# Making all projections of a token tile when its rows are there, in a fused mixer, text, attention and feed-forward kernel

## The diff under test

The projections of both halves (queries and keys) and the values of tiles 0 and 1 are made in one place, ahead of the stacks; the values of those tiles go to other banks. GpSimd sets the zeros and ones of V at the start, ahead of the gather of the embeddings. GpSimd adds the residual input of tile 1 (`biased_input(1)`) ahead of the two gates of tile 1. ScalarE's queue issues the mixer weights ahead of the tokens. ScalarE splits the second half right after the key stack of pair 0.

```diff
--- before.py
+++ after.py
@@ -47,7 +47,7 @@
 
 
 BY_TENSOR = (0, 1, 3, 5)
-FIRST = {1: [("W", 0, 0), ("W", 0, 1), ("W", 1, 0), ("W", 1, 1)], 6: [("F", 2, 0)], 7: [("V", 1, 0)]}
+FIRST = {6: [("F", 2, 0)], 7: [("V", 1, 0)]}
 BETWEEN = {1: [("Q", 3, 0)], 2: [("Q", 5, 0)],
            3: [("W", 2, 0)], 5: [("V", 0, 1), ("V", 0, 2)], 7: [("V", 1, 1), ("V", 1, 2)]}
 AFTER = {1: [("K", 3, 0)], 2: [("K", 5, 0)], 3: [("W", 2, 1)], 4: [("V", 0, 0)]}
@@ -65,8 +65,7 @@
     return units + AFTER.get(i, [])
 
 
-UNITS = [("P", 1, 0), ("Q", 0, 0), ("K", 0, 0), ("Q", 1, 0), ("K", 1, 0), ("M", 0, 0), ("M", 0, 1), ("M", 1, 0),
-         ("P", 1, 1), ("P", 1, 2)]
+UNITS = [("Q", 0, 0), ("K", 0, 0), ("Q", 1, 0), ("K", 1, 0), ("M", 0, 0), ("M", 0, 1), ("M", 1, 0)]
 UNITS += [u for i in range(1, HPAIRS) for u in _step(i)]
 UNITS += [("T", 6, 0), ("X", 7, 0), ("T", 6, 1), ("V", 2, 0), ("T", 7, 0), ("V", 2, 1), ("T", 7, 1), ("V", 2, 2),
           ("R", 0, 1), ("V", 3, 0), ("V", 3, 1), ("V", 3, 2), ("R", 0, 0)]
@@ -75,8 +74,6 @@
 
 def place(unit):
     kind, pr, f = unit
-    if kind == "P":
-        return (0, 3)[pr]
     if kind == "M":
         return 1 if f else (0, 2)[pr % 2]
     return (2, 0)[(pr + f + (pr == HPAIRS - 1)) % 2]
@@ -186,7 +183,7 @@
 
         PAIRS = [ctx.enter_context(nc.psum_tensor(f"banks{i}", [P, 1024], f32)) for i in range(4)]
         bank = [PAIRS[i // 2][:, 512 * (i % 2):512 * (i % 2) + 512] for i in range(8)]
-        VALUES = (bank[0][:, 0:MODEL], bank[1][:, 0:MODEL], bank[7][:, 0:MODEL])
+        VALUES = (bank[2][:, 0:MODEL], bank[4][:, 0:MODEL], bank[7][:, 0:MODEL])
         RES = (bank[2][:, 0:MODEL], bank[5][:, 0:MODEL], bank[6][:, 0:MODEL])
 
         def stack_bank(u):
@@ -291,6 +288,11 @@
 
             g.memset(nhalf[:, :], -0.5)
             g.memset(half[:, :], 0.5).then_inc(s["consts_ready"], 1)
+            g.memset(V[:, :, :, :], 0.0).then_inc(s["zeros_ready"], 1)
+            pool.wait_ge(s["zeros_ready"], 1)
+            for b in range(2):
+                g.memset(V.rearrange("p t (c b j) w -> p t c b j w", b=2, j=4)[:, :, :, b, :, HD * (1 - b)], 1.0) \
+                    .then_inc(s["zeros_ready"], 1)
             pool.wait_ge(s["loaded_tok"], 16)
             g.indirect_dma_start(emb_sb[:, :], None, emb, bass.IndirectOffsetOnAxis(tok_sb[:, 0:1], 0)) \
                 .then_inc(s["gathered"], 16)
@@ -319,9 +321,9 @@
             pool.wait_ge(s["sg_ready"], 1)
             gate(0, 0)
             gate(0, 1)
+            biased_input(1)
             gate(1, 0)
             gate(1, 1)
-            biased_input(1)
             inverse_root("mix", 0, 1, ve_m, rs_m)
             pool.dma_start(wgu_sb[:, :, :, :], wgu).then_inc(s["loaded_ffw"], 16)
             pool.wait_ge(s["text_step"], 2)
@@ -331,11 +333,6 @@
             pool.dma_start(wd_sb[:, :, :], wd).then_inc(s["loaded_ffw"], 16)
             for t in range(3):
                 inverse_root("att", t, t + 1, ve_a, rs_a)
-            g.memset(V[:, :, :, :], 0.0).then_inc(s["zeros_ready"], 1)
-            pool.wait_ge(s["zeros_ready"], 1)
-            for b in range(2):
-                g.memset(V.rearrange("p t (c b j) w -> p t c b j w", b=2, j=4)[:, :, :, b, :, HD * (1 - b)], 1.0) \
-                    .then_inc(s["zeros_ready"], 1)
 
             def split_max(pr):
 
@@ -375,8 +372,8 @@
         def _(act):
             a = nc.scalar
 
+            act.dma_start(wkvq_sb[:, :], wkvq).then_inc(s["loaded_wkvq"], 16)
             act.dma_start(tok_sb[:, :], tokens).then_inc(s["loaded_tok"], 16)
-            act.dma_start(wkvq_sb[:, :], wkvq).then_inc(s["loaded_wkvq"], 16)
             act.dma_start(wb_sb[:, :, :], wbt).then_inc(s["loaded_wb"], 16)
             a.activation(wake[0:1, :], ones[0:1, 0:1], ACT.Exp).then_inc(s["ew_ready"], 1)
             act.wait_ge(s["loaded_wkvq"], 16)
@@ -422,12 +419,6 @@
                 a.activation(text[:, k, 1, :], src, ACT.Copy, scale=srec[:, k:k + 1]).then_inc(s["text_act"], 1)
 
 
-            for n in range(2):
-                t0, rows = TILES[n]
-                act.wait_ge(s["xt_tr"], n + 1)
-                a.copy(xlnT[:, :, t0:t0 + rows], XT[n][:, 0:CH * P].rearrange("p (c w) -> p c w", c=CH)[:, :, 0:rows]) \
-                    .then_inc(s["xt_copied"], 1)
-
             def high_halves(pr):
 
                 for qk, dst in enumerate((q_hi, k_hi)):
@@ -452,16 +443,24 @@
                                   VALUES[t][0:rows, :].rearrange("p (c b j d) -> p c b j d", b=2, j=4, d=HD)[:, :, b])
                 last.then_inc(s["v_ready"], 1)
 
+            for n in range(2):
+                t0, rows = TILES[n]
+                act.wait_ge(s["xt_tr"], n + 1)
+                a.copy(xlnT[:, :, t0:t0 + rows], XT[n][:, 0:CH * P].rearrange("p (c w) -> p c w", c=CH)[:, :, 0:rows]) \
+                    .then_inc(s["xt_copied"], 1)
+
+            act.wait_ge(s["zeros_ready"], 3)
+            value_copies(0)
             high_halves(0)
-            act.wait_ge(s["zeros_ready"], 3)
+            value_copies(1)
             for u in UNITS:
                 kind, pr, f = u
                 if kind == "Q" and pr:
                     query_stack(pr, stack_bank(u))
                 elif kind == "K":
                     key_stack(pr, stack_bank(u))
-                elif kind == "P" and f == 2:
-                    high_halves(pr)
+                    if pr == 0:
+                        high_halves(1)
                 elif kind == "W" and f:
                     value_copies(pr)
                 elif kind == "T":
@@ -899,30 +898,30 @@
                     last = tr(XT[n][:, P * c:P * c + rows], xln[0:rows, n, P * c:P * c + P], ident[0:rows, 0:rows])
                 last.then_inc(s["xt_tr"], 1)
 
-            def first_projections(n, qk):
-                if n < 2:
-                    pe.wait_ge(s["xt_copied"], n + 1)
+            def projections(c, t):
+                if t < 2:
+                    pe.wait_ge(s["xt_copied"], t + 1)
                 else:
                     pe.wait_ge(s["xt_copied_last"], 1)
-                last = project(PAIRS[0][:, 512 * qk:512 * qk + S], qk, 0, *TILES[n])
-                if n == 2:
-                    last.then_inc(s["qk_mm"], 1)
+                for qk in range(2):
+                    last = project(PAIRS[(0, 3)[c]][:, 512 * qk:512 * qk + S], qk, c, *TILES[t])
+                    if t == 2:
+                        last.then_inc(s["qk_mm"], 1)
 
             columns(0)
             keep_warm(bank[7], WARM_NORM[1])
-            first_projections(0, 0)
+            projections(0, 0)
+            projections(1, 0)
             columns(1)
-            first_projections(0, 1)
+            for kc in range(CH):
+                values(0, kc)
+            projections(0, 1)
             columns(2)
-            for n in range(1, 3):
-                for qk in range(2):
-                    first_projections(n, qk)
-
-            def projections(c, t):
-                for qk in range(2):
-                    last = project(PAIRS[3][:, 512 * qk:512 * qk + S], qk, c, *TILES[t])
-                    if t == 2:
-                        last.then_inc(s["qk_mm"], 1)
+            projections(1, 1)
+            projections(0, 2)
+            projections(1, 2)
+            for kc in range(CH):
+                values(1, kc)
 
             def stack(pr, qk, dst):
 
@@ -1024,9 +1023,9 @@
                         name, value = read_out(before)
                         pe.wait_ge(s[name], value)
                     holder[place(u)] = u
-                if kind == "P":
-                    projections(pr, f)
-                elif kind in "QK":
+                if kind in "QK":
+                    if pr < 2:
+                        pe.wait_ge(s["v_ready"], pr + 1)
 
                     if pr == 3:
                         pe.wait_ge(s["low_ready"], 4)
@@ -1034,9 +1033,6 @@
                         pe.wait_ge(s["stacked"], 2 * BY_TENSOR.index(pr) + "QK".index(kind) - 1)
                     stack(pr, "QK".index(kind), stack_bank(u))
                 elif kind == "M":
-                    if u == ("M", 2, 0):
-
-                        pe.wait_ge(s["v_ready"], 2)
                     scores_by_query(u, PAIRS[place(u)])
                 elif kind == "X":
                     maxima_to_rows(u)
```

## The computation

```python
# per batch entry: 256 mixer tokens + 77 text tokens = 333 rows of 256 (three token tiles: 128, 128, 77)
q, k, v = proj(Wq), proj(Wk), proj(Wv)                  # mixer, from x
ew = exp(w_bias * local_mask); ek = exp(k)
y = sigmoid(q) * (ew @ (ek * v)) / (ew @ ek)
h = layernorm(y @ out_w + out_b + flatten(x)) * ln_g + ln_b
txt = embedding gather, positions, causal conv, two softmax-weighted tables
h = concat([h, txt], axis=tokens)
n = layernorm(h)                                        # "xln"
Q, K, V = n @ Wq.T, n @ Wk.T, n @ Wv.T                  # 16 heads of 16
h = h + softmax(causal(Q @ K.T / 4)) @ V @ Wo.T
h = h + (silu(layernorm(h) @ Wg.T) * (layernorm(h) @ Wu.T)) @ Wd.T
```

## Baseline

| what | value |
| --- | --- |
| median of 3 runs | 80.31 us |
| the profiled execution, its own time | 79.82 us |
| its span on the slowest core | 78.1 us |
| granted TensorE clock, all cores | 0.993 to 1.0 |
| PE / DVE / ACT / POOL busy | 68.4 / 54.7 / 33.0 / 32.1 us |
| chain that ended last | PE 64%, DVE 15%, POOL 7%, ACT 6%, issue 4% |

### Profiler output for the unedited kernel

The page is one execution under the profiler, slowest core; times in us unless marked ns, Lnnn a source line. Parts: engine busy times, 40 slices in busy tenths (PEclk is TensorE's granted clock), DMA queues, the critical chain, the costliest instruction groups (busy, mean ns, idle before and its releaser), DMA issues.

```text
span 78.1 us, 1606 instructions; the slowest of 8 cores (77.2 to 78.1 us)
## 1 busy us (share of the span) xinstructions
PE 68.4 (88%) x564; PEld 43.9 (56%) x564; DVE 54.7 (70%) x140; ACT 33.0 (42%) x78; POOL 32.1 (41%) x88
## 2 busy tenths in 40 slices
PE   5969999956784999999999999699999999999930
PEld 2337389843243975983544365343576367677910
DVE  3716447997787174874977879978997985965850
ACT  0720679112211145144975674648500067754400
POOL 5540034393749000311258567667600610573400
PEclk9999999999999999999999999999999999999999
DMA  0889818946999201001101100000000000000004
GB/s 1 174 191 290 222 41 242 409 154 78 186 168 136 49 12 37 16 19 36 45 21 38 31 24 0 0 8 0 0 8 0 0 0 0 0 0 0 0 7 167
DMA packets 3965, 5.49 MB, mean 70 GB/s; under 512 B 1117, under 2 KB 2806, under 8 KB 3958
## 3 DMA queue, kind: packets, MB, share of 16 engines
q1 hardware_dynamic: 3262, 3.78, 16.4%
q0 software_dynamic: 320, 1.20, 9.6%
q10 hardware_dynamic: 376, 0.43, 2.8%
HBM read 5.73 MB, written 0.34 MB: 78 GB/s over the span
## 4 chain that ended last, share of the span: by engine, by line
PE 64%; DVE 15%; POOL 7%; ACT 6%; issue 4%; DVEq 0%; ACTq 0%; POOLq 0%
PE banks L1112 7%; PE banks L798 7%; PE banks L992 6%; PE banks L881 6%; PE banks L1131 4%; PE banks L957 4%; PE banks L948 4%; PE banks L1010 4%; DVE rden L544 3%; PE banks L981 3%; ACT probs L472 3%; DVE mx L659 3%; PE banks L810 3%; PE banks L821 2%; DVE xln L581 2%
## 5 line engine op out<-in xcount | busy, mean ns | idle before, releaser
L659 DVE TENSOR_REDUCE mx<-banks 111x2 f32<-111x222 f32 (+2 forms) x24 | 13.8, 612 | 4.6 <-PE banks L957 4.2
L472 ACT ACTIVATE probs<-banks 128x666 f32<-128x666 f32 (+2 forms) x24 | 11.0, 509 | 4.5 <-PE banks L981 4.4
L364 POOL TENSOR_SCALAR_AFFINE_SELECT probs<-probs 128x256 f32<-128x256 f32 (+1 forms) x24 | 8.9, 386 | 6.1 <-ACT probs L472 6.1
L798 PE MATMUL banks<-const-bfloat16-1.0 128*128 128x512 bf16 x26 | 8.3, 457 | 0.8 <-PEq L1205 0.8
L371 POOL TENSOR_TENSOR hTl<-hh,hTh 128x333 f16<-128x333 f32 x5 | 4.0, 805 | 6.6 <-ACT hTh L495 6.4
L881 PE MATMUL banks<-xlnT,wqkv_sb 128*128 128x128 f32 (+1 forms) x48 | 6.1, 277 | 0.0
L881 PEld LDWEIGHTS banks<-xlnT,wqkv_sb 128*128 128x128 f32 x48 | 5.7, 192 | 0.5 <-ACT xlnT L428 0.5
L348 POOL TENSOR_SCALAR mhl<-mx 111x6 f16<-111x6 f32 x8 | 2.1, 259 | 9.4 <-DVE mx L659 9.2
L992 PE MATMUL banks<-probs,V 128*32 128x333 f32 (+2 forms) x96 | 5.8, 345 | 0.0
L1112 PE MATMUL banks<-xfl,wgu_sb 128*128 128x333 f16 x20 | 5.8, 306 | 0.0
L1112 PE MATMUL banks<-xfh,wgu_sb 128*128 128x333 f16 x20 | 5.8, 305 | 0.0
(11 more groups left out here) (145 smaller groups left out, 144.1 us busy)
## 6 DMA issues: line engine op xcount, KB each, us to landing
wqkv_sb<-in_wqkv_t SPq DMA_DIRECT2D x1, 768.0 KB, 4.1
wgu_sb<-in_wgu POOLq DMA_DIRECT2D x1, 768.0 KB, 7.4
sel_sb<-in_select SPq DMA_DIRECT2D x1, 512.0 KB, 5.2
rows_sb<-in_rows SPq DMA_DIRECT2D x1, 384.0 KB, 6.2
wd_sb<-in_wd POOLq DMA_DIRECT2D x1, 384.0 KB, 7.2
xs<-in_x_mix SPq DMA_DIRECT2D x2, 128.0 KB, 2.6
wb_sb<-in_wbt ACTq DMA_DIRECT2D x1, 256.0 KB, 5.1
xf<-in_x_flat SPq DMA_DIRECT2D x1, 256.0 KB, 6.6
```

The costliest lines, as they stand in the source:

```text
L364: g.affine_select(out=blk, in_=blk, compare_op=ALU.is_ge, fill=0.0, base=0, pattern=[[0, 2], [1, rows]], channel_multiplier=-1).then_inc(s ...
L472: a.activation(probs[0:rows, pr, :, QOFF[kt]:QOFF[kt] + QW[kt]], pair[0:rows, :].rearrange("p (e w) -> p e w", e=2)[:, :, off:off + QW[kt] ...
L659: last = v.tensor_reduce(mx[0:QT, pr, t, :], both[:, :, off:off + QT * (t + 1)], axis=AX.X, op=ALU.max)
L798: mm(dst, ones[:, 0:P], ones, start=True, stop=True)
```

## Measured

The edit cost 4.2% of the run time.

The changed kernel took 84.09 us (median of 4 runs, 83.01 to 84.67) against 80.15 us of the kernel before (79.95 to 80.38, 4 runs): a ratio of 1.042, 95% interval 1.027 to 1.057. The change makes the kernel 4 to 5% slower, outside the range of the prediction.

A forecast was written before the change was run, and what follows sets the result against it. Bound first by the start and mixer chain, then TensorE until the first scores, then VectorE's row maxima. 2.0 us of early gains against 3.6 us moved ahead, smaller gaps filled and 0.9 regained: +0.1 to +0.2, so 80.4 us, range 79.5 to 81.1.

The forecast's parts named there:

- The early pieces: Start and mixer, first chain: three pieces (weights, mixer product of tile 1, normalisation of tile 2) come off, 2.0 us in all.
- the weights: Start: ScalarE waits 1.29 us for the mixer weights; issued one place earlier, they land some 0.5 us sooner.
- the mixer wait: Mixer: VectorE's 0.52 us wait for the mixer product of tile 1, residual made last by GpSimd, goes: 0.5 us.
- the normalisation of tile 2: Before the transpose of tile 2: with V's zeros set early, 1.44 us becomes 0.4; TensorE's 0.99 us stand goes: 1.0 us.
- The work moved ahead: Ahead of the first stacks: 3.6 us of projections and values; net, stacks 1.2 us later, first row maxima about 1.1.
- The 0.9 us for which VectorE had stood: Before the maxima of pair 1: VectorE's 0.92 us idle comes back, since the moved matmuls were in TensorE's way.
- a net of 0.1 to 0.2 us: Where the first maxima are transposed: 1.1 us later less 0.9 regained, so +0.1 to +0.2 us.
- nothing after it changes: Behind the transpose of the first maxima: the rest of the kernel keeps its time, no change.
- The strongest slower case: Scores of pair 1: ScalarE's fuller queue holds them up, 81.0 us; chance of any slower result 0.30.

## Looking back

### Why the prediction was right and wrong

The main cause of the 4 to 5%: with the values of tiles 0 and 1 made early, TensorE has nothing to do for 1.9 us ahead of the first transposed maxima, where it waits for VectorE's low halves, and the granted clock falls to half in or behind that stand on all eight cores, for 3.4 to 10.2 us. With eight matmuls of ones put into the stand, and nothing else changed, the clock was 0.996 to 1.0 on every core of the traced execution and the kernel took 80.48 us instead of 84.09. The reverse test agrees: with the same value matmuls taken out of the kernel before, less work took 83.59 us instead of 80.14.

- The early pieces were forecast at 2.0 us: 0.5 from the weights, 0.5 from the mixer wait, 1.0 from the normalisation of tile 2. With these three pieces alone the kernel took 77.89 us against 80.09, and the first transposed maxima came 1.93 us sooner. In the mean of the cores the first statistics came 0.4 us sooner, those of tile 1 another 0.5, the end of the normalisation of tile 2 another 1.0: term by term as forecast. The normalisation of tile 2 went from 1.44 to 0.41 us, as read: it had been held for as long as GpSimd zeroed V beside it. By the Trainium skill, "SBUF — State Buffer", the section "Who interferes with whom", VectorE and GpSimd share one pair of ports under an exclusive lock, and the loser is blocked, not slowed; by that rule, the trace agrees in the main: the normalisation started 0.08 us after the zeroing and ended 0.15 us after it (25.20 against 25.05 us). Had its whole 0.41 us of work come after the zeroing, it would have ended later, so it was held for most of its way and not from its start.
- The work moved ahead was forecast to put the first stacks 1.2 us later and the first row maxima 1.1 us. The traces show 1.4 and 1.3 us (27.45 to 28.85 us and 29.65 to 30.98 us, means of the cores); without the one core that had an early dip of the clock they are 1.2 and 1.2 us.
- The 0.9 us for which VectorE had stood was forecast to come back, for a net of 0.1 to 0.2 us at the first transposed maxima. They came 0.3 us later (34.88 to 35.20), and 0.15 without that one core. Where the clock was kept by filling the stand, they came at 34.84 and the kernel took 80.48 us, beside a forecast of 80.4.
- The step that failed is "nothing after it changes". It took the matmuls that had been in TensorE's way as a pure obstacle. They were also what TensorE did while VectorE made the second low halves. Without them it idled 1.9 us, and the remainder of the kernel, 42.4 to 42.9 us before, became 43.4 to 45.8. The row of the granted clock was at full speed before, so the sum held no term for it; the length of TensorE's own gaps after the change was never added up. What the clock cost, read from cores of one execution of the kernel without these values, is 1.2 to 1.4 us for 3.4 us at half speed and 3.6 to 3.9 us for 10.2.
- The strongest slower case that was named, scores of pair 1 held up by ScalarE at 81.0 us, is not what happened. VectorE's six maxima ran as one block.
- That it is the stand and not the denser run ahead of it is shown from both sides. The fill makes the run denser still and saves the clock. The kernel before, in its old order, with only the value matmuls left out, stood 1.86 us and lost the clock on five of eight cores: 83.59 us with less work to do. With the values alone put back into the stand, all projections still early, the kernel took 79.10 us.
- The early dip of the clock at 19 to 22 us on one core, the slowest, is a side effect that was not isolated. There TensorE now stands 0.7 us ahead of a text transpose where it had stood 0.3. In the traces it came on one core of the changed kernel and on one core in each of two variants with the same start (values put back; four fill matmuls), and on none with the early pieces alone. It costs about 1 us on that core and does not explain the other seven.

The sum counted TensorE's waits and left its clock out. By the Trainium skill, "TensorE: Matmul & The Clock Gate", Part 1, the engine's clock has two states, set by how busy it has been of late. By that rule, the trace agrees: the granted clock of every low stretch is 0.50, and with the stand filled the low stretch behind it is gone. No run here says what exactly is counted. On two cores the fall is recorded 0.1 us after the stand of 1.9 us begins, on another 1.4 us after it ends, and the same stand of 1.86 us cost the clock on five cores and not on three; why is open.

### What to carry to other kernels

Before moving work ahead, ask what else the engine does at the place it leaves: a matmul that seems to be in the way may be what keeps TensorE busy through another engine's wait. Add up TensorE's gaps of the new order, not only the path; where one like the 1.9 us of this kernel opens in dense work, leave some real work there (79.10 us here) or fill it with matmuls of ones that end before the wait does (80.17 us with four, 80.48 with eight). Filling only won back the clock here, beside 80.1 us of the kernel before. When a change bundles several pieces, time the cheap ones alone: here they were worth 2.2 us (77.89 us), more than any kernel with the new order, and the bundle hid it.

### What the runs showed of the hardware

- In the traced executions a TensorE stand of 1.9 us between dense stretches brought the clock from 1.0 to 0.5 on 8 of 8 cores in two kernels; 1.86 us did on 5 of 8, 1.03 us on 1 of 8, 0.16 us on none. The mean clocks of all executions agree on the long ones: 0.979 or less on all 72 cores with 1.9 us, on 44 of 48 with 1.86 us. With 1.03 us it was 10 of 80, against 7 of 88 of the kernel before beside it (without one of 86.50 us), so no more than without a stand. In the kernel before, a stand of 0.99 us elsewhere cost no core its clock.
- The clock does not come back at once when the work does: it stayed at half for 3.4 to 13.7 us, different from core to core of one execution. In the kernel without the values, TensorE was busy without a gap through all 10.2 us of the longest low stretches.
- Half a clock does not double the time. With one program and the same stand, the time from the first transposed maxima to the end was 42.4 to 42.5 us on cores that kept the clock and 43.7 to 46.3 on those that lost it: 1.2 to 3.9 us for 3.4 to 10.2 us at half speed. A matmul's record goes from 0.30 to 0.49 us and not to double, and two row maxima of VectorE take 0.92 us at either clock.
- GpSimd's zeroing of V (1.37 us) beside VectorE's own zeroing of the stacks (1.03 us) at the start slowed neither: VectorE's took 1.03 us without it too, and GpSimd's 1.37 us in the other place too. Beside a float32 normalisation of 0.41 us the zeroing kept VectorE at it for 1.44 us.
